# Moving work between the engines in three layers of a four-layer graph network

### Which function is being tuned?

```python
h      = relu(layernorm(x))
att    = sigmoid(concat(h[src], h[dst]) @ W_att + b_att)
msg    = att * (h[src] @ W_msg + b_msg)
a      = segment_sum(msg, dst)                 # sums by destination
r, z   = sigmoid(gates(W_ih a + b_ih + W_hh h + b_hh))
n      = tanh(W_in a + b_in + r * (W_hn h + b_hn))
new    = n + z * (h - n)
```

### What does the change do?

In the first layer the selections of half 1 go from GpSimd to VectorE, as one operation of 512 columns. In the third layer TensorE starts each bank with the identity times the residual rows and adds the sums to it, and ScalarE copies the bank out; VectorE's addition is gone. In the gated layer the sums are made transposed (rows as the stationary operand, the selection moving), ScalarE copies them straight to `aT`, the transposes and VectorE's copy are gone, and the node transposes and ScalarE's ReLUs and evictions stand in another order.

```diff
@@ selections
+                if fresh is not None:
+                    eng.wait_ge(fresh[i.phase], i.lap * (16 * NT) + 16 * NT)
+                    eng.tensor_tensor(rel_now[:, c, :], win[:, i.phase, c * J:(c + 1) * J, D], rel[:, now],
+                                      ALU.add).then_inc(made_rel[c], 1)
+                    wait_apart(eng, made_rel[c], i.value + 1)
+                    eng.tensor_copy(rel[:, now], rel_now[:, c, :])
                 eng.tensor_tensor(sel[:, c], ids[:].rearrange("p (o q) -> p o q", o=1)
...
@@ fused
-                sel_on_dve = ((), (0, 1), (1,))[kind]
+                sel_on_dve = ((1,), (0, 1), (1,))[kind]
@@ fused, act_program
+                    def bring_result(i, c):
+                        if c == 0 and i.at_least(BUFS):
+                            act.wait_ge(st[i.phase], i.lap * 16)
+                        act.wait_ge(s["ndone"], i.value * 2 + (c + 1))
+                        act.activation(res[:, i.phase, c * J:(c + 1) * J, 0:D],
+                                       psum[:, 5 + c, :].rearrange("p (j d) -> p j d", j=J),
+                                       ACT.Copy).then_inc(s["res"], 1)
...
                             if i.at_least(1):
                                 root_half(act, "o", NT, i.plus(-1))
+                            bring_result(i, 0)
                             if has(i, LEAD + 2):
                                 edge_relu(i.plus(LEAD + 2))
+                            bring_result(i, 1)
@@ fused, dve_program
-                        residual(i, c)
+                        if kind != 2:
+                            residual(i, c)
@@ fused, pe_program
+                        if kind == 2:
+                            pe.wait_ge(nl[i.phase], i.lap * 16 + 16)
+                            pe.matmul(psum[:, 5 + c, :], ident[:], nx_[:, i.phase, c * J:(c + 1) * J, 0:D],
+                                      start=True, stop=False)
@@ gated_layer, act_program: the order of a step
                         if i.at_least(1):
                             gates(i.plus(-1), 1)
-                        evacuate_h(i, 0)
                         evacuate_sums(i, 0)
                         if i.at_least(1):
                             candidate(i.plus(-1), 1)
-                        if has(i, LEAD + 1):
-                            edge_relu(i.plus(LEAD + 1))
+                        if has(i, 1):
+                            node_relu(i.plus(1), 0)
+                        evacuate_h(i, 1)
                         if has(i, LEAD):
                             edge_sigmoid(i.plus(LEAD))
                             edge_messages(i.plus(LEAD))
                         gates(i, 0)
-                        evacuate_h(i, 1)
                         evacuate_sums(i, 1)
                         candidate(i, 0)
+                        if has(i, LEAD + 1):
+                            edge_relu(i.plus(LEAD + 1), 0)
                         if has(i, 1):
-                            node_relu(i.plus(1), 0)
+                            evacuate_h(i.plus(1), 0)
+                        if has(i, LEAD + 1):
+                            edge_relu(i.plus(LEAD + 1), 1)
+                        if has(i, 1):
                             node_relu(i.plus(1), 1)
@@ gated_layer, dve_program
-                        bring_sums(i, 0)
...
-                        bring_sums(i, 1)
@@ gated_layer, pe_program, half
-                        sums(pe, i, c, 1, None).then_inc(s["agg"], 1)
+                        for j in range(J):
+                            mm = pe.matmul(psum[:, 1, j * P:(j + 1) * P], win[:, i.phase, c * J + j, 0:D],
+                                           sel[:, c, j, :], start=True, stop=True)
+                        mm.then_inc(s["agg"], 1)
...
                         pe.matmul(psum[:, BANK_NH, :], wh[:, 2 * D:3 * D], h, start=True, stop=True)
-                        pe.wait_ge(s["base"], g + 1)
-                        for k in range(J):
-                            mm = pe.transpose(psum[:, 0, k * P:(k + 1) * P], summed[:, k * P:(k + 1) * P], ident[:])
-                        mm.then_inc(s["atr"], 1)
                         pe.matmul(psum[:, BANK_Z[c], :], wh[:, D:2 * D], h, start=True, stop=False)
+                        if c == 0:
+                            node_transpose(i, 1)
+                        elif has(i, 1):
+                            node_transpose(i.plus(1), 0)
+                        pe.wait_ge(s["aT"], g + 1)
                         if c == 0 and has(i, LEAD):
                             edge_products(i.plus(LEAD))
-                        pe.wait_ge(s["aT"], g + 1)
```

More of the change, by code:

```diff
@@ L746, in load_rows, with selections @@
                                  ).then_inc(brought[i.phase], 16)
-            def selections(eng, sel_made, sums_done, i, c, copied=None, fresh=None):
+            def selections(eng, sel_made, sums_done, i, c, copied=None, fresh=None, made_rel=None):
                 if i.at_least(1):
@@ L770, in selections @@
                     return
+                if fresh is not None:
[4 more added lines that the diff above has]
+                    eng.tensor_copy(rel[:, now], rel_now[:, c, :])
                 eng.tensor_tensor(sel[:, c], ids[:].rearrange("p (o q) -> p o q", o=1)
                                   .broadcast_to([P, J, P]),
-                                  rel[:, now].rearrange("p (w o) -> p w o", o=1).broadcast_to([P, J, P]),
+                                  (rel[:, now] if fresh is None else rel_now[:, c, :])
+                                  .rearrange("p (w o) -> p w o", o=1).broadcast_to([P, J, P]),
                                   ALU.is_equal).then_inc(sel_made[c], 1)
@@ L779, in ready, with sums @@
                 pe.wait_ge(sel_made[c], i.value + 1)
-            def sums(pe, i, c, bank, node_w):
+            def sums(pe, i, c, bank, node_w, added=False):
                 for j in range(J):
@@ L786, in sums @@
                         pe.matmul(o, nhT[:, c, j * P:(j + 1) * P], node_w, start=True, stop=False)
-                    mm = pe.matmul(o, sel[:, c, j, :], win[:, i.phase, c * J + j, 0:D], start=node_w is None, stop=True)
+                    mm = pe.matmul(o, sel[:, c, j, :], win[:, i.phase, c * J + j, 0:D], start=node_w is None and not added,
+                                   stop=j == J - 1 or not added)
                 return mm
@@ L1212, in dve_program @@
                     for c in sel_on_dve:
-                        selections(dve, sel_made, s["ndone"], number(0), c)
+                        selections(dve, sel_made, s["ndone"], number(0), c, None, fresh, (s["rel0"], s["rel1"]))
                     def result_stats(i):
@@ L1219, in finish @@
                     def finish(i, c):
-                        residual(i, c)
+                        if kind != 2:
+                            residual(i, c)
                         if c in sel_on_dve and has(i, 1):
-                            selections(dve, sel_made, s["ndone"], i.plus(1), c)
+                            selections(dve, sel_made, s["ndone"], i.plus(1), c, None, fresh, (s["rel0"], s["rel1"]))
                     def body(i):
@@ L1316, in node_sums @@
                             pe.wait_ge(s["res"], i.value * 2 + (c - 1))
-                        sums(pe, i, c, 5 + c, node_w if dense else None).then_inc(s["ndone"], 1)
+                        if kind == 2:
+                            pe.wait_ge(nl[i.phase], i.lap * 16 + 16)
+                            pe.matmul(psum[:, 5 + c, :], ident[:], nx_[:, i.phase, c * J:(c + 1) * J, 0:D],
+                                      start=True, stop=False)
+                        sums(pe, i, c, 5 + c, node_w if dense else None, kind == 2).then_inc(s["ndone"], 1)
                     if n_w:
@@ L1363, in gated_layer @@
                 names = ["w", "bias", "sums", "ga0", "ga1", "ga2", "ga3", "nl0", "nl1", "nl2", "nl3", "st0", "st1", "st2", "st3", "ms0", "ms1", "ms2", "ms3", "wl0", "wl1", "wl2", "wl3", "index", "eh", "etr", "eev", "emm",
-                         "dot", "att", "sig", "part", "msg", "sel0", "sel1", "nh", "ntr", "nev", "agg", "base", "atr",
+                         "dot", "att", "sig", "part", "msg", "sel0", "sel1", "nh", "ntr", "nev", "agg",
                          "aT", "gate", "t1", "t2", "n", "d", "dz", "new", "res"]
@@ L1374, in gated_layer @@
                 LAST_G = GROUPS - 1
-                summed, change = masked[:, 0, :], masked[:, 1, :]
+                change = masked[:, 1, :]
                 hd_of = [masked[:, 2 + a, :].rearrange("p (j d) -> p j d", j=J) for a in range(2)]
@@ L1441, in act_program, with edge_relu @@
                 def act_program(act):
-                    def edge_relu(e):
+                    def edge_relu(e, q):
                         a = e.par
-                        act.wait_ge(ga[e.phase], e.lap * 32 * J + 32 * J)
+                        if q == 0:
```

(61 more changed lines are left out.)

### What did one profiled run look like?

How to read it: one execution, slowest core, us unless ns; L and a number is a source line. 1 busy time by engine, 2 the same in 40 slices (tenths; PEclk the granted TensorE clock), 3 DMA queues, 4 the chain that set the end, 5 groups by cost and what they waited for, 6 DMA issues and landing times. The chain is left out here.

```text
span 2809.7 us, 58988 instructions
## 1 busy us (share of the span) xinstructions
PE 2182.5 (78%) x13734; PEld 1757.9 (63%) x13734; DVE 2020.3 (72%) x4951; ACT 1736.8 (62%) x4659; POOL 1585.3 (56%) x2172
## 2 busy tenths in 40 slices
PE   1688889889859888847676663699999999998454
PEld 0588888888849888836666662355555555554343
DVE  6567778777727777648999993488888888876332
ACT  0255555555539888837666652588888888875332
POOL 0578888888765455127777755765555555400122
PEclk9999999999969999978989885799999999999555
DMA  0456655655648888746887874445444444431998
GB/s 15 110 153 176 177 172 171 177 169 169 175 117 260 263 265 267 239 147 180 248 243 240 244 232 131 120 146 151 149 142 135 150 148 142 128 125 57 372 409 331
DMA packets 495820, 522.92 MB, mean 186 GB/s; under 512 B 56056, under 2 KB 410880, under 8 KB 495680
## 3 DMA queue, kind: packets, MB, share of 16 engines
q1 hardware_dynamic: 457264, 430.58, 47.9%
q0 software_dynamic: 38416, 90.78, 12.2%
HBM read 339.91 MB, written 181.24 MB: 185 GB/s over the span
## 5 line engine op out<-in xcount | busy, mean ns | idle before, releaser
L787 PE MATMUL psum<-wide,sel 128*128 128x128 f32 x3136 | 532.9, 288 | 28.2 <-DMA wide<-rows_later 13.8
L855 POOL DMA_INDIRECT wide<-x_w,src_at x392 | 379.8, 969 | 173.1 <-issue 83.3
L787 PEld LDWEIGHTS psum<-wide,sel 128*128 128x128 f32 x3136 | 453.1, 204 | 34.9 <-DMA wide<-rows_later 18.0
L786 PE MATMUL psum<-w_all,nhT 128*128 128x128 f32 x1568 | 316.1, 284 | 122.2 <-POOL rel L768 49.4
L765 POOL TENSOR_SCALAR sel<-ids,rel_now 128x128 f32<-128x128 f32 x588 | 346.7, 604 | 31.4 <-POOL rel_now L759 20.5
L786 PEld LDWEIGHTS psum<-w_all,nhT 128*128 128x128 f32 x1568 | 242.4, 195 | 142.0 <-ACT nhT L1007 60.7
L1397 POOL DMA_INDIRECT wide<-x_w,src_at x196 | 218.9, 1117 | 84.6 <-issue 44.8
L1163 DVE TENSOR_TENSOR wide<-psum,wide 128x512 f32<-128x512 f32 x294 | 197.9, 685 | 85.9 <-PE psum L787 81.0
L855 POOL DMA_INDIRECT wide<-in_x,src_at x196 | 190.0, 969 | 86.7 <-issue 46.4
L1397 POOL DMA_INDIRECT wide<-x_w,dst_at x196 | 198.0, 1010 | 63.5 <-issue 61.7
L391 POOL DMA_DIRECT2D out_x<-wide x49 | 43.5, 888 | 320.3 <-DVE wide L383 304.7
(11 more groups left out here) (178 smaller groups left out, 5702.3 us busy)
## 6 DMA issues: line engine op xcount, KB each, us to landing
wide<-x_w SPq DMA_DIRECT2D x196, 520.0 KB, 13.7
x_w<-wide SPq DMA_DIRECT2D x147, 520.0 KB, 3.0
wide<-rows_later SPq DMA_DIRECT2D x1176, 64.0 KB
rows_later<-wide SPq DMA_DIRECT2D x147, 256.0 KB
wide<-rows_first SPq DMA_DIRECT2D x392, 64.5 KB
wide<-in_x SPq DMA_DIRECT2D x49, 512.0 KB
newT<-wide SPq DMA_DIRECT2D x49, 512.0 KB, 3.1
wide<-newT SPq DMA_DIRECT2D x49, 512.0 KB, 11.7
```

Of the source, the lines that this page charges most:

```text
L786: pe.matmul(o, nhT[:, c, j * P:(j + 1) * P], node_w, start=True, stop=False)
L787: mm = pe.matmul(o, sel[:, c, j, :], win[:, i.phase, c * J + j, 0:D], start=node_w is None, stop=True)
L855: pool.indirect_dma_start(gx_[:, e.phase, k, :], None, x_in, bass.IndirectOffsetOnAxis(src_at[:, a, k:k + 1], 0)).then_inc(ga[a], 16)
```

### How long did it take before?

| | |
|---|---|
| median of 3 runs | 2814.2 us (2809.02 to 2815.47) |
| the profiled execution, time and span | 2811.14 us, 2809.7 us |
| TensorE, VectorE, ScalarE, GpSimd busy, share of the span | 78%, 72%, 62%, 56% |
| first layer, 80 to 740 us: TensorE, VectorE, ScalarE, GpSimd busy | 584.90, 491.48, 349.97, 523.58 us |
| most of the third layer, 1290 to 1660 us: the same | 256.52, 358.03, 248.82, 277.54 us |
| gated layer, 1660 to 2540 us: the same | 772.02, 670.50, 647.55, 465.53 us |
| granted TensorE clock in these three stretches | 0.99, 0.88, 0.94 |

### What happened to the run time?

The kernel now needs 1.2% more time.

The kernel became slower: 2845.81 us (2844.7 to 2848.37) against 2814.23 us (2809.02 to 2815.47), a ratio of 1.0119 with a 95% interval of 1.0105 to 1.0133, or 32 us more. The forecast was 15 us more.

What follows compares the result with a forecast made beforehand. It bounded layers separately: GpSimd's selections in the first, a ring through ScalarE in the third, the ring of gate, candidate input and recurrent matmul in the gated. 39 us gained, 44 and 10 lost: 15 us slower, 2829 us; range 2772 to 2862.

Steps and rivals of the forecast that it cites:

- First layer, forecast 39 us gained: First layer: TensorE waits for GpSimd's selections; moving half to VectorE gains 0.8 us per step of 49, 39 us.
- The price on VectorE: First layer: VectorE takes up the moved selections as about 1.1 us per step and has that much spare.
- Third layer, forecast 44 us lost: Third layer: two evictions behind ScalarE's root lengthen the ring by about 0.55 us each; 0.9 us per step, 44 us lost.
- The 0.2 us per step that the forecast let the relieved VectorE give back: Third layer: VectorE, less loaded without its two additions, gives back about 0.2 us per step.
- The residual rows added by a matmul on TensorE "cost little": Third layer: TensorE has room for the residual matmuls, so they cost little; no figure given.
- Gated layer, forecast 10 us lost: Gated layer: reordered ReLUs and an eviction make ScalarE reach the gates later; 0.2 us per step, 10 us lost.
- The forecast's own terms: Gated layer: ScalarE reaches the gates about 5.9 us after the matmul instead of 5.1; the shorter path returns about half.
- the strongest way to the other side: Gated layer: TensorE's own work holds it, so about 1 us per step comes off, 2770 us; faster by over 0.2%: 0.32.
- the ring of gate, candidate input and recurrent matmul: Gated layer: TensorE was waiting for this ring, although eight transposes and two copies go.

### Why the forecast had the right side and half the size

The main cause of the measured outcome: in two layers the change put ScalarE's work at places that lie in the ring which sets the length of a step, and the work that it took from VectorE and TensorE did not shorten those rings. The third layer lost 46.7 us in this way and the gated layer 24.7 us, against 39.7 us that the first layer gained.

- **First layer, forecast 39 us gained, measured 39.7 us.** The forecast said that TensorE waits for GpSimd's selections and that VectorE has room for half of them. TensorE's wait for GpSimd fell from 48.3 to 5.2 us. The price on VectorE was wrong: it was put at 1.1 us per step and is 2.3 us, because a small addition of 0.15 us stands still while GpSimd's large one runs and takes 1.41 us. It stayed inside VectorE's spare time of 3.1 us per step (137.9 us of waits for ScalarE's roots, which come before each normalization, in 44 steps). So the sum came out right although this term did not, and that is luck.
- **Third layer, forecast 44 us lost, measured 46.7 us.** The forecast said that ScalarE's messages, VectorE's statistics, ScalarE's root of them and the ReLUs form a ring, and that the two evictions, placed behind the root, lengthen it by 1.1 us per step. From the root to the next messages it takes 2.77 us instead of 1.74 us, 1.03 us more, and the step 9.80 us instead of 8.72 us. With this layer's part alone undone the kernel took 2798.3 us, 47 us less. With one eviction moved ahead of the root, into ScalarE's wait, it took 2823.9 us and the layer was 21.5 us shorter: about half of the loss for one of two evictions. The 0.2 us per step that the forecast let the relieved VectorE give back did not come: ScalarE's wait for VectorE's statistics was 2.09 us and is 2.06 us.
- **The residual rows added by a matmul on TensorE "cost little".** Taking this matmul out gave nothing back: without it the layer was 12 us longer (451.6 us, one execution). TensorE then stands still for longer (4.10 us at a stretch in the step looked at), and its edge products behind that, which are in the ring, ran at the lower clock in 33 of 41 steps instead of 11. A step with slow products is about 0.65 us longer than one without. The forecast had no term for the clock.
- **Gated layer, forecast 10 us lost, measured 24.7 us: this is the step that failed.** The forecast counted 0.2 us per step; the steady steps became 0.79 us longer (16.49 to 17.28 us). A step has two halves. In the half that took on eight edge ReLUs the forecast's reading held: ScalarE reaches the gates 6.03 us after the recurrent matmul (forecast 5.9, before 5.13), the path behind gives 0.52 us back, and 0.38 us per step remain. The forecast's own terms give this too, 0.8 us less half of it; it counted 0.2 us without a reason. The other half, the one with the messages, had no term, and it lost 0.41 us. The change moved the eviction of the node rows ahead of the messages, and that eviction waits until VectorE has read the earlier rows, a wait that comes from the reuse of a buffer and that the order of ScalarE's program doesn't show. ScalarE stood still there for 2.50 us. With the eviction alone moved behind the messages the kernel took 2816.6 us; with four node ReLUs moved into ScalarE's remaining wait as well it took 2790.3 us, and the half steps were 8.45 and 7.60 us against 8.60 and 7.89 us before the change. The layer lost less than 49 times 0.79 us because its start and its last six steps became 8.5 us shorter, which the forecast had not counted either.
- **"The gated layer is held by TensorE's own work, so the transposes and the waits for the sums come off each half", the strongest way to the other side,** would have given 2770 us. It is half true. The forecast said that TensorE was waiting for the ring of gate, candidate input and recurrent matmul, but TensorE was busy 482 of 500 us there, and its matmuls did not pause at that place: only its weight loads waited, 0.42 and 0.57 us. The change took 1.1 us per step from it, yet the ring was nearly as long as its work and became longer. TensorE now stands still for 1.08 and 1.37 us ahead of the recurrent matmul. Where ScalarE no longer came late, as in the kernel of 2790.3 us, part of the saving showed: 16.05 us per step against 16.49 us before the change.

What stays open: no kernel undid the first layer's part alone, so its gain is read from its stretch, 568.3 to 569.9 us in all seven kernels that have it. A kernel with the third layer's part undone and the gated layer's two moves together wasn't tried; by the stretches it would take about 2798 - 55 = 2743 us, an estimate. Nor was GpSimd's large addition in the first layer moved, so what VectorE's standing still costs in the total is not known.

### What carries over to other kernels?

In this kernel an operation was nearly free in its engine's wait and cost nearly its full length behind it, even on an engine that is only 62% busy. Before moving an operation, find the ring that sets the step (which engine waits for which, once around), and put the operation where its engine waits. Then look at both of its sides, at what it waits for itself (buffers that somebody still reads are the hidden ones) and at who reads its result; idle time of the same half step took in four node ReLUs without loss, while four destination ReLUs, which VectorE reads at once, made the kernel 32 us slower. And price a change per layer or stage from a mark that each step leaves, since a gain of 40 us and losses of 47 and 25 us look like one small number in the total.

### What did the runs show of the hardware?

**A small VectorE addition waits out a large GpSimd one.** An addition of 128x4 elements with both inputs in SBUF took 1413 ns in the mean of 43. In 42 of them GpSimd's 128x1024 addition of 2.18 us had started first, and VectorE's ended within 0.07 us of its end; the one without it took 151 ns. The Trainium skill, page "SBUF — State Buffer", section "Who interferes with whom", says that a VectorE instruction with two SBUF inputs contends with a GpSimd instruction that reads SBUF, that the lock on the shared ports is exclusive, and: "Issue order, not op shape, decides who blocks." The trace agrees: the addition that came second took 1.36 and 1.57 us in the two steps shown, for at most 0.15 us of its own work.

**Less work for TensorE made the ring slower.** In the third layer the mean granted clock was 0.89 before the change, 0.91 with the residual matmuls on TensorE and 0.84 without them (one execution). In that last kernel, after a wait of 4.10 us, a matmul of 192 columns took 0.85 us instead of 0.49 us, at a granted clock of 0.50, the lower of the two levels, 1.2 instead of 2.4 GHz. The Trainium skill, page "TensorE: Matmul & The Clock Gate", section "HAM oscillation — how this bites in real kernels", describes a matmul kernel whose waits between tiles make every tile start at the lower clock. The trace agrees: 33 of 41 steps had products at the lower clock. Since these products stand in the ring with ScalarE, the lower clock shows in the step, 10.25 us against 9.54 us, and not only in TensorE's busy time.
